# Late residual of two batches spread over the fill of an expert stage, and masks built behind the first power

## The chip, the cores and the metric

The kernel runs on one core of a Trainium2 chip. A core has a matrix engine (TensorE, PE in the profile), a vector engine (VectorE, DVE), an activation engine (ScalarE, ACT), a general engine (GpSimd, POOL), and a queue that issues transfers (SyncE, SP). Each engine runs its own instructions in order, and engines wait for each other by semaphores. The metric is the device time of one execution in microseconds (us). A wait in front of an instruction holds everything that is queued behind it on the same engine.

## What is computed

The input `x` is 16 batches of 512 tokens with 256 features. Two blocks follow, each with a residual:

```
x = x + layernorm(attn(layernorm(x)))      # a gated delta rule over 16 heads
x = x + layernorm(ffn(layernorm(x)))       # a mixture of 8 experts, 2 chosen for each token
```

The second block is the one that matters here:

```
V = x @ Wv.T + bv
r = V @ Wg.T + bg                          # router, 8 scores a token
c = sqrt(sum(pv * pv)) / sqrt(8)           # pv = V times 8 projections for each expert
s = ln(r) + sigmoid(alpha) * ln(c)
w, sel = softmax(top 2 of s)
delta = sum over the 2 chosen experts of w * (silu(V @ W1.T + b1) @ W2.T + b2)
out = x + layernorm(V + delta)
```

## The kernel before

The kernel has three stages: a norm of the input, the attention (the longest, up to about 4441 us), and the experts (`phase_experts`, from line 1548 on). Between the attention and the experts all engines meet at a barrier. The sum of the attention lies in SBUF, in the tile `acc`: 4 chunks of 128 tokens for each batch.

For batches 0 to 13 the residual of the attention (`x + layernorm(...)`) is made while the attention still runs. Batches 14 and 15 (`EARLY` is 14) get theirs in the expert stage; this is the "late residual". Its steps are, with the engine of each: `l_x` (SP loads the batch's x, 512 KB), `x_bn0` (VectorE, statistics of 4 chunks), `x_mv0` and `x_ve0` (VectorE, mean and variance), `x_rs0` (GpSimd, the power -1/2), `x_sh0` (VectorE, a shift), `x_y1` (ScalarE, the norm applied to 4 chunks in place) and `x_x1` (VectorE, x added). Then batch 14 or 15 is ready for what every batch goes through.

The expert stage is a pipeline written out by hand. `EXPERT_ORDER` names every step with a lag. `body(t)` issues slot t: for a step with lag k it issues the work of batch t - k, and within the slot the steps of all batches are issued in the order of the list. As each engine takes its instructions in this order, the list fixes the queue of every engine. The largest lag is 6, so there are 22 slots (0 to 21). Slot 0 holds no compute, slots 1 to 5 fill the pipeline, and slots 16 to 21 drain it.

What every batch goes through, with the lag of each step:
- The second norm: `x_bn1`, `x_mv1`, `x_ve1`, `x_rs1` (a power on GpSimd), `x_sh1`, all of lag 1; `x_xf` of lag 2 on ScalarE; `x_turn` of lag 2 (transposes on PE); `x_xT` of lag 3 (eviction on ScalarE).
- Hidden layer: `h_mm0` and `h_mm1` (lag 3, PE), `h_th`, `h_z` (ScalarE), `h_s` (VectorE).
- Router: `q_mm` (PE), `q_b`, `q_sq`, `q_c2` (lag 3); `q_cn` (lag 4, a power on GpSimd that holds it for 5.4 us); the `r_` steps (lag 4), among them `r_rstd`, a power on GpSimd; `t_max` (lag 4) and the other `t_` steps (lag 5) up to `t_we`; `w_turn` and `w_mm` on PE (lag 5); `w_hw0`, `w_hw1` on VectorE.
- Values: `w_V0` (lag 4) and `w_V1` (lag 5), 8 matmuls each on PE into the banks `e_ob`; `w_b`, `w_out` on PE (lag 5).
- The end: `o_bn`, `o_mv`, `o_ve`, `o_rs` (a power), `o_sh`, then `o_n0` (lag 5) and `o_n1` (lag 6) on ScalarE, which empty the banks `e_ob`; `o_sum` (GpSimd, lag 6) adds `acc`, and `o_store` writes out. `w_V0` of a batch waits for `o_n0` of the batch before, and `w_V1` for `o_n1`, as they write the same banks.

`settle` (line 256) is an addition of one element on VectorE that stands ahead of some steps and reads nothing that matters.

Before slot 0, SP issues five loads of weights (`load_weights`), and GpSimd builds masks and constants (`build_masks`, nine instructions, each waiting for the one before). Their readers wait for a semaphore: `t_max` of batch 0 (slot 4) and `w_mm` of batch 0 (slot 5).

In the order of before, the late residual's steps stand at the head of the list with lag 0: in slots 14 and 15 they come before everything else on their engines, and are issued as one chain. `x_bn1` (lag 1) of the same batch follows in the next slot.

Of the kernel before, what the change touches and what calls it, by code (L numbers as in the profile page):

```python
# [32 lines left out]
NB, T = 16, 512  # L33
# [40 lines left out]


EXPERT_ORDER = """
    l_x x_bn0.0 x_mv0.0 x_ve0.0 x_rs0.0 x_sh0.0 x_y1.0 x_x1.0 o_sh1.6 t_idx.5 o_n1.6 t_gap.5 t_idxf.5 t_e2.5
    t_hot.5 t_den.5 t_sh0.5 q_cn.4 w_V1.5 h_th1.4 t_sh1.5 t_w.5 t_we.5 x_bn1.1 h_s0.4 w_turn.5 x_xT.3 w_T.5 h_z1.4
    r_sum.4 h_mm0.3 x_mv1.1 r_mean.4 w_b0.5 w_mm.5 o_sum.6 r_cen.4 r_cen2.4 w_b1.5 w_hw0.5 w_hw1.5 r_var.4 q_mm.3
    x_xf.2 w_out0.5 x_ve1.1 r_vare.4 r_rstd.4 q_b.3 q_sq.3 h_s1.4 w_out1.5 x_rs1.1 q_c2.3 o_bn0.5 r_n0.4 o_mv0.5  # L80
    r_n1.4 h_th0.3 o_ve0.5 r_score.4 h_z0.3 o_rs0.5 o_bn1.5 x_turn.2 h_mm1.3 r_bias.4 o_mv1.5 o_sh0.5 o_ve1.5
    o_store.6 o_rs1.5 x_sh1.1 t_max.4 o_n0.5 w_V0.4
""".split()


def lags_of(order):
# [109 lines left out]
def active(i, n):  # L196
    return not isinstance(i, int) or 0 <= i < n
# [427 lines left out]
EARLY = 14  # L625
# [922 lines left out]
def phase_experts(nc, c, a, w_dram, acc, out):  # L1548

    with Phase(nc) as ctx:  # L1550
# [66 lines left out]
        def load_weights():  # L1617
            for name, dst, src in loads:
                sp.dma_start(dst, src).then_inc(s_w[name], 16)
# [21 lines left out]
        def load(i, p):  # L1641
            if (yield "l_x"):
                s.need(sp, i - EARLY - 2, "x_x1")
                s.loaded(sp.dma_start(x_in[p][:], a["x"][bass.ds(i, 1)].rearrange("a p c d -> p (a c) d")), f"x_in{p}")

        def normed(dst, src, k, m):
            return act.activation(dst, src, ACT.Identity, bias=shift[:, k, m:m + 1], scale=rstd[:, k, m:m + 1])  # L1647
# [25 lines left out]
        def late_residual(i, p):  # L1673


            n = i - EARLY
            tiles = acc[:, bass.ds(i * CH, CH), :]
            if (yield "x_bn0"):
                s.need(dve, n - 1, "x_mv0")
                for m in range(CH):  # L1680
                    ins = dve.bn_stats(stats[:, 0, m, :], tiles[:, m, :])
                s.done(ins, "x_bn0")
            yield from spreads(i, n, 0, slice(0, CH), ["x_bn0"], "x_mv0", "x_ve0", "x_rs0", "x_sh0", "x_y1")
            if (yield "x_y1"):
                s.need(act, n, "x_sh0")
                for m in range(CH):
                    ins = normed(tiles[:, m, :], tiles[:, m, :], 0, m)
                s.done(ins, "x_y1")
            if (yield "x_x1"):
                s.need(dve, n, "x_y1")  # L1690
                s.need_dma_of(dve, n, "x_in", n % 2)
                s.done(dve.tensor_tensor(tiles, tiles, x_in[p][:], ALU.add), "x_x1")

        def norm_x(i, p):
            tiles = acc[:, bass.ds(i * CH, CH), :]
            if (yield "x_bn1"):
                s.need(dve, i - 1, "x_mv1")
                s.need(dve, i - EARLY, "x_x1")
                for m in range(CH):
                    ins = dve.bn_stats(stats[:, 1, m, :], tiles[:, m, :])  # L1700
                s.done(ins, "x_bn1")
            yield from spreads(i, i, 1, slice(0, CH), ["x_bn1"], "x_mv1", "x_ve1", "x_rs1", "x_sh1", "x_xf")
            if (yield "x_xf"):
                s.need(act, i, "x_sh1")
                s.need(act, i - 1, "x_turn")
                for m in range(CH):
                    ins = normed(xf[:, m, :], tiles[:, m, :], 1, m)
                s.done(ins, "x_xf")
            if (yield "x_turn"):
                s.need(pe, i, "x_xf")  # L1710
                free(pe, i, "x_turn")
                for k in range(KT):
                    for m in range(CH):
                        ins = pe.transpose(turn[k][:, m * P:(m + 1) * P], xf[:, m, k * P:(k + 1) * P], c["ident"][:])  # L1714
                s.done(ins, "x_turn")
            if (yield "x_xT"):
                s.need(act, i, "x_turn")
                s.need(act, i - 2, "q_mm", "h_mm1", "w_V1")
                for k in range(KT):
                    ins = act.copy(xT[p][:, k, :], turn[k][:])  # L1720
                s.done(ins, "x_xT")

        def router_products(i, p):
            if (yield "q_mm"):
                s.need(pe, i, "x_xT")
                free(pe, i, "q_mm")
                if i == 0:
                    pe.wait_ge(s_w["made"], 16)
                for m in range(CH):
                    for k in range(KT):  # L1730
                        ins = pe.matmul(rb[:, m * NR:(m + 1) * NR], xT[p][:, k, m * P:(m + 1) * P], wrx[:, k, :],  # L1731
                                        start=k == 0, stop=k == KT - 1)
                s.done(ins, "q_mm")
            if (yield "q_b"):
                s.need(dve, i, "q_mm")
                s.need(dve, i - 2, "r_score")
                s.need(dve, i - 1, "q_sq")
                r = rb[:, 0:CH * NR].rearrange("p (c n) -> p c n", n=NR)
                bias = rowb[:].unsqueeze(1).broadcast_to([P, CH, NR])
                dve.tensor_tensor(rv[p][:, :, 0, :], r[:, :, 0:E], bias[:, :, 0:E], ALU.add)  # L1740
                s.done(dve.tensor_tensor(pv[:], r[:, :, E:NR], bias[:, :, E:NR], ALU.add), "q_b")
            if (yield "q_sq"):
                s.need(act, i, "q_b")
                s.need(act, i - 1, "q_c2")
                s.done(act.activation(pv2[:].rearrange("p c e n -> p c (e n)"), pv[:], ACT.Square, scale=PP ** -0.5), "q_sq")
            if (yield "q_c2"):
                s.need(dve, i, "q_sq")
                s.need(dve, i - 1, "q_cn")
                s.done(dve.tensor_reduce(c2[:], pv2[:], AX.X, ALU.add), "q_c2")
            if (yield "q_cn"):  # L1750
                s.need(pool, i, "q_c2")
                s.need(pool, i - 2, "r_score")
                s.done(pool.tensor_tensor(rv[p][:, :, 1, :], c2[:],  # L1753
                                          c["half"][:].unsqueeze(1)[:, :, 0:E].broadcast_to([P, CH, E]), ALU.pow),
                       "q_cn")

        def hidden(i, p, m):
            if (yield f"h_mm{m}"):
                s.need(pe, i, "x_xT")
                free(pe, i, f"h_mm{m}")  # L1760
                if i == 0:
                    pe.wait_ge(s_w["made"], 16)
                for k in range(KT):
                    ins = pe.matmul(hb[m][:], w1x[:, k, m * P:(m + 1) * P], xT[p][:, k, :], start=k == 0,  # L1764
                                    stop=k == KT - 1)
                s.done(ins, f"h_mm{m}")
            if (yield f"h_th{m}"):
                s.need(act, i, f"h_mm{m}")
                s.need(act, i - 1, f"h_s{m}")
                s.done(act.activation(hth[:, m, :], hb[m][:], ACT.Tanh, bias=b1h[:, m:m + 1], scale=0.5), f"h_th{m}")  # L1770
            if (yield f"h_z{m}"):
                s.need(act, i, f"h_mm{m}")
                s.need(act, i - 1, f"h_s{m}")
                s.done(act.activation(hz[:, m, :], hb[m][:], ACT.Identity, bias=b1c[:, m:m + 1]), f"h_z{m}")
            if (yield f"h_s{m}"):
                s.need(dve, i, f"h_z{m}", f"h_th{m}")
                s.need(dve, i - 2, "w_out1")
                s.done(dve.scalar_tensor_tensor(hw[p][:, m, :], hth[:, m, :], 1.0, hz[:, m, :], ALU.add, ALU.mult),
                       f"h_s{m}")
# [173 lines left out]
        def body(t):  # L1953
            threads = []
            for lag in range(E_LAGS + 1):
                i, p = t - lag, (t + lag) % 2
                if active(i, NB):
                    threads += [(thread, lag) for thread in
                                ([load(i, p), late_residual(i, p)] if i >= EARLY else []) + [norm_x(i, p), router_products(i, p), hidden(i, p, 0), hidden(i, p, 1),
                                 route(i, p), values(i, p, 0), values(i, p, 1), finish(i, p, 0), finish(i, p, 1),  # L1960
                                 leave(i, p)]]
            issue_slot(E_LAG, threads)
# [2 lines left out]
        dve.memset(still[:], 0.0).then_inc(s_still, 1)  # L1965
        dve.wait_ge(s_still, 1)
        load_weights()
        build_masks()
        for t in range(NB + E_LAGS):
            body(t)  # L1970

        for p in range(2):
            sp.wait_ge(s.sem(f"y_out{p}"), 16 * NB // 2)
# [44 lines left out]
```

## Time and profile before

| | us |
|---|---|
| three runs | 4772.99, 4779.81, 4781.04 |
| median | 4779.81 |
| the profiled execution | 4777.68 |
| its span, first to last instruction | 4776.2 |
| expert stage within the span | from 4442.6 to the end |
| busy, of the span | PE 98%, VectorE 87%, ScalarE 71%, GpSimd 66% |

A row in order of time gives: start in us from the span's start, length in us, engine, line of the kernel, operation, what it writes and reads with the shapes, how many instructions are merged; in brackets, how long the engine was idle before and what released it. A row of stretches gives: from and to, length, busy time and count of PE, of PE's weight loads, VectorE, ScalarE and GpSimd, then the granted TensorE clock as a share of 2.4 GHz (0.50 is the lower level of 1.2 GHz), the DMA engines' busy share and the GB/s.

Many steps share a helper's line: L1647 is every norm on ScalarE (x_xf, x_y1, o_n0, o_n1, told apart by the tile written: `e_xf`, `acc`, `e_yo`), L1666 every power of x_rs and o_rs (4 columns for x_rs, 2 for o_rs), L1669 every shift, L1663 every x_ve and o_ve, L1658 every x_mv and o_mv. L1808 is r_rstd, L1753 q_cn, L1692 x_x1, L1681 x_bn0, L1764 h_mm, L1908 w_V, L1714 x_turn, L1627 the first mask, L1948 o_sum, L1790 r_sum, L1896 w_hw.

### The profile page before, as it was taken

The page shows a single profiled execution, that of the slowest core. Times are in us where ns is not written, and L with a number is a line of the kernel's source. Part 1 is how long each engine was busy: PE and PEld are TensorE (multiplying, and loading weights), DVE is VectorE, ACT ScalarE, POOL GpSimd, SP SyncE. Part 2 cuts the span into 40 slices and gives each one's busy share as a digit, 9 for nine tenths or more (in the row PEclk, how much of TensorE's full clock was granted, in tenths as well). Part 3 has the DMA queues.
Part 4 walks back from the last instruction along what each step waited for, and adds up shares of the span by engine and source line. Part 5 has one row for each costly group of instructions (what it writes and reads, how often), then busy time and mean ns, then how long its engine had stood idle before and what let it go on. Part 6 is the DMA issues. An engine that isn't in the chain of part 4 may idle for free. (4 is left out here: it accounts for less than half of the span.)

```text
span 4776.2 us, 140986 instructions
## 1 busy us (share of the span) xinstructions
PE 4666.4 (98%) x44336; PEld 3735.3 (78%) x44336; DVE 4140.4 (87%) x9914; ACT 3397.6 (71%) x10287; POOL 3153.8 (66%) x4511
## 2 busy tenths in 40 slices
PE   6999999999999999999999999999999999999797
PEld 4788888888888888888888888888888888888565
DVE  6888888888888888888888888888888889998576
ACT  5777777777777777777777777777777777777443
POOL 5666666666666666666666666666666667777565
PEclk9999999999999999999999999999999999999899
DMA  5111111111111111111111111111111111211010
GB/s 179 48 33 44 33 53 35 41 43 41 46 33 44 33 53 33 44 36 48 46 33 44 33 52 33 44 33 50 40 39 43 34 53 42 61 46 44 20 40 32
DMA packets 206732, 212.94 MB, mean 45 GB/s; under 512 B 17218, under 2 KB 180180, under 8 KB 206036
## 3 DMA queue, kind: packets, MB, share of 16 engines
q1 hardware_dynamic: 206036, 204.06, 13.8%
q8 instruction: 388, 6.36, 0.5%
q14 instruction: 308, 2.52, 0.2%
HBM read 186.31 MB, written 17.70 MB: 43 GB/s over the span
## 5 line engine op out<-in xcount | busy, mean ns | idle before, releaser
L1015 DVE SCALAR_TENSOR_TENSOR cv<-ps_a,wqkv,cv 128x511 f32<-128x511 f32 (+2 forms) x1536 | 1145.6, 746 | 182.1 <-ACT cv L1008 161.9
L1220 POOL TENSOR_TENSOR bm<-bat,mask 128x256 f16<-128x256 f32 x1536 | 1032.2, 693 | 0.6
L1000 PE MATMUL ps_a<-xin,wqkv 128*128 128x512 f32 x2048 | 1001.9, 612 | 3.0 <-PEq L109 1.5
L1270 ACT ACTIVATE m<-b 128x256 f16<-128x256 f32 x1536 | 596.7, 388 | 376.5 <-PE b L1265 376.4
L1008 ACT ACTIVATE cv<-ps_a,wqkv 128x512 f32<-128x512 f32 x512 | 352.2, 688 | 553.4 <-PE ps_a L1000 553.2
L1281 DVE TENSOR_TENSOR tt<-tt,b 128x256 f16<-128x256 f16 x1536 | 635.2, 414 | 116.0 <-PE b L1276 115.6
L1323 ACT CAST tt<-bu 128x256 f16<-128x256 f32 x1536 | 578.3, 376 | 1.0 <-PE b L1276 0.4
L1455 PE MATMUL ps_a<-wout,yT 128*128 128x256 f32 x2048 | 547.7, 390 | 0.5 <-ACT yT L1449 0.5
L1000 PEld LDWEIGHTS ps_a<-xin,wqkv 128*128 128x128 f32 x2048 | 349.7, 191 | 250.7 <-issue 250.7
L1148 PE MATMUL ps_b<-wgate,xin 128*128 128x256 f32 x2048 | 494.9, 384 | 0.2 <-DVE vtok L1171 0.2
L1197 DVE SCALAR_TENSOR_TENSOR bat<-ps_a,w,dec 128x256 f32<-128x256 f32 x1024 | 435.5, 477 | 40.4 <-DVE w L1067 22.6
L1215 POOL TENSOR_TENSOR tt<-bat,first 128x512 f16<-128x512 f32 x256 | 297.2, 1161 | 258.9 <-PE b L1302 258.8
L1276 PE MATMUL b<-m,tt 128*128 128x64 f16 x6144 | 432.4, 193 | 2.7 <-ACT m L1270 2.5
L1265 PE MATMUL b<-tt,bm 128*128 128x64 f16 x6144 | 432.5, 193 | 1.8 <-DVE tt L1281 1.6
L1318 PE MATMUL bu<-tt,m 128*128 128x64 f16 x6144 | 430.5, 192 | 2.5 <-ACT m L1270 1.7
L1276 PEld LDWEIGHTS b<-m,tt 128*128 128x128 f16 x6144 | 347.9, 98 | 90.6 <-issue 42.1
L1148 PEld LDWEIGHTS ps_b<-wgate,xin 128*128 128x128 f32 x2048 | 369.2, 190 | 40.1 <-DVE vtok L1171 0.4
L1265 PEld LDWEIGHTS b<-tt,bm 128*128 128x128 f16 x6144 | 327.8, 98 | 87.8 <-issue 45.4
L1071 POOL TENSOR_TENSOR kend<-w,dec 128x8 f32<-128x8 f32 x128 | 26.9, 210 | 554.9 <-ACT dec L1120 554.9
L1455 PEld LDWEIGHTS ps_a<-wout,yT 128*128 128x128 f32 x2048 | 359.8, 191 | 33.8 <-ACT yT L1449 0.7
L1426 POOL TENSOR_TENSOR rms<-rms,minus_half 128x2 f32<-128x2 f32 x512 | 359.1, 701 | 40.1
L1391 PE MATMUL co<-uu,bat 128*128 128x128 f32 x2048 | 374.9, 275 | 0.1
(258 smaller groups left out, 12232.4 us busy)
## 6 DMA issues: line engine op xcount, KB each, us to landing
xin<-xT_scratch SPq DMA_DIRECT2D x128, 512.0 KB, 4.0
grow<-g_scratch SPq DMA_DIRECT2D x256, 256.0 KB, 4.6
gam<-g_scratch SPq DMA_DIRECT2D x256, 96.0 KB, 2.8
n_x<-in_x SPq DMA_DIRECT2D x16, 512.0 KB, 4.1
xT_scratch<-acc SPq DMA_DIRECT2D x16, 512.0 KB, 4.9
out_y<-e_yo SPq DMA_DIRECT2D x16, 512.0 KB, 2.6
gate_tok<-in_x SPq DMA_DIRECT2D x56, 128.0 KB, 2.9
wqkv<-in_w_qkv SPq DMA_DIRECT2D x32, 128.0 KB, 3.1
```

The costliest lines, as they stand in the source:

```text
L1000: ins = pe.matmul(ps[:], wqkv[:, k, j * P:(j + 1) * P], xin[p][:, k, :], start=k == 0, stop=k == KT - 1)
L1015: s.done(dve.scalar_tensor_tensor(y[:, r:], ps[:, 0:T - r], tap[:, j, TAPS - 1 - r:TAPS - r], y[:, r:], ALU.mult, ALU.add), f"a_tap{j}{r}")
L1148: ins = pe.matmul(ps_b[:, m * 2 * DV:(m + 1) * 2 * DV], xin[p][:, k, t], wg[:, k, :], start=k == 0, stop=k == KT - 1)
L1197: ins = dve.scalar_tensor_tensor(bat[:, p:p + 2, u, :], ps[:, n * 2 * P:(n + 1) * 2 * P] .rearrange("p (q t) -> p q t", q=2), col(w1[p], u ...
L1220: s.done(pool.tensor_tensor(half_of(bm[:, l, units(g), :], l, 1), half_of(bt[:, units(g), :], l, 1), half_of(c["mask"][:, l, :].unsqueeze( ...
L1265: ins = pe.matmul(half_bank(bank, l)[:, k], bm[:, l, u, :], half_of(tt[:, 0], l, 0)[:, u], start=True, stop=True)
L1270: s.done(act.mul(half_of(m1[:, l, units(g), :], l, 0), half_bank(bank, l), -1.0), f"b_Me{l}{g}")
L1276: ins = pe.matmul(half_bank(bank, l)[:, k], tt[:, 1, u, :], half_of(m1[:, l], l, 0)[:, u], start=True, stop=True)
L1281: s.done(dve.tensor_tensor(even, even, half_bank(bank, l), ALU.add), f"b_Ve{l}{g}")
L1318: ins = pe.matmul(half_bank(bu, l)[:, k], m1[:, l, u, :], half_of(tt[:, 1], l, 1)[:, u], start=True, stop=True)
L1323: s.done(act.copy(half_of(tt[:, 1, units(g), :], l, 1), half_bank(bu, l)), f"b_Ue{l}{g}")
L1455: ins = pe.matmul(ps_a[m % 2][:, 0:D], yT[:, h, :], wo[:, h, :], start=h == 0, stop=h == 1)
```

## The change

The order list loses the late residual's steps at its head, and gets them near its end with lags 0 to 3: `x_sh0.2 x_y1.2 x_x1.3 x_bn0.0 x_mv0.1 x_ve0.1 x_rs0.1`, between `x_sh1` and `t_max`; `l_x` keeps its place. `body` no longer issues `load` and `late_residual` for batches 14 and 15 in their own slots. It issues batch 14 as if it were batch 1 of the pipeline and batch 15 as if it were batch 3 (`LATE_FROM` is 1, and two slots lie between them). So batch 14 has l_x and x_bn0 in slot 1, x_mv0, x_ve0 and x_rs0 in slot 2, x_sh0 and x_y1 in slot 3, x_x1 in slot 4; batch 15 has the same in slots 3, 4, 5 and 6. `build_masks` is called behind the body of slot 1, that is behind the first x_rs1 on GpSimd.

```diff
@@ -74,13 +74,16 @@
 EXPERT_ORDER = """
-    l_x x_bn0.0 x_mv0.0 x_ve0.0 x_rs0.0 x_sh0.0 x_y1.0 x_x1.0 o_sh1.6 t_idx.5 o_n1.6 t_gap.5 t_idxf.5 t_e2.5
+    l_x o_sh1.6 t_idx.5 o_n1.6 t_gap.5 t_idxf.5 t_e2.5
     t_hot.5 t_den.5 t_sh0.5 q_cn.4 w_V1.5 h_th1.4 t_sh1.5 t_w.5 t_we.5 x_bn1.1 h_s0.4 w_turn.5 x_xT.3 w_T.5 h_z1.4
     r_sum.4 h_mm0.3 x_mv1.1 r_mean.4 w_b0.5 w_mm.5 o_sum.6 r_cen.4 r_cen2.4 w_b1.5 w_hw0.5 w_hw1.5 r_var.4 q_mm.3
     x_xf.2 w_out0.5 x_ve1.1 r_vare.4 r_rstd.4 q_b.3 q_sq.3 h_s1.4 w_out1.5 x_rs1.1 q_c2.3 o_bn0.5 r_n0.4 o_mv0.5
     r_n1.4 h_th0.3 o_ve0.5 r_score.4 h_z0.3 o_rs0.5 o_bn1.5 x_turn.2 h_mm1.3 r_bias.4 o_mv1.5 o_sh0.5 o_ve1.5
-    o_store.6 o_rs1.5 x_sh1.1 t_max.4 o_n0.5 w_V0.4
+    o_store.6 o_rs1.5 x_sh1.1 x_sh0.2 x_y1.2 x_x1.3 x_bn0.0 x_mv0.1 x_ve0.1 x_rs0.1 t_max.4 o_n0.5 w_V0.4
 """.split()
+
+
+LATE_FROM = 1
@@ -1954,9 +1957,12 @@
                 i, p = t - lag, (t + lag) % 2
+                late = EARLY + (i - LATE_FROM) // 2
+                if EARLY <= late < NB and (i - LATE_FROM) % 2 == 0:
+                    threads += [(thread, lag) for thread in (load(late, late % 2), late_residual(late, late % 2))]
                 if active(i, NB):
                     threads += [(thread, lag) for thread in
-                                ([load(i, p), late_residual(i, p)] if i >= EARLY else []) + [norm_x(i, p), router_products(i, p), hidden(i, p, 0), hidden(i, p, 1),
+                                [norm_x(i, p), router_products(i, p), hidden(i, p, 0), hidden(i, p, 1),
@@ -1965,9 +1971,10 @@
         load_weights()
-        build_masks()
         for t in range(NB + E_LAGS):
             body(t)
+            if t == 1:
+                build_masks()
```

## Rows read from the trace of the kernel before

**Rows 1.** The page: busy us, share of the span and instructions of each engine

```profile
PE 4666.4 (98%) x44336; PEld 3735.3 (78%) x44336; DVE 4140.4 (87%) x9914; ACT 3397.6 (71%) x10287; POOL 3153.8 (66%) x4511
```

**Rows 2.** Busy time by stretch, from one r_rstd to the next

```profile
4503.90:4523.97 20.07, 19.18 (x83) 14.22 (x83) 13.49 (x66) 8.38 (x17) 11.75 (x7) 0.84 0.07 27
...
4592.52:4612.59 20.07, 19.18 (x84) 14.18 (x83) 13.49 (x66) 8.38 (x17) 11.74 (x7) 0.84 0.07 27
4612.59:4630.98 18.39, 17.50 (x82) 12.88 (x82) 13.49 (x66) 8.38 (x17) 11.73 (x7) 0.91 0.11 39
4630.98:4655.13 24.15, 18.34 (x82) 12.94 (x82) 16.75 (x78) 10.49 (x21) 12.76 (x7) 0.86 0.17 59
4655.13:4679.22 24.09, 18.28 (x82) 12.88 (x82) 16.75 (x78) 10.45 (x21) 12.76 (x7) 0.86 0.06 23
4679.22:4695.94 16.72, 15.83 (x82) 11.53 (x82) 13.49 (x66) 8.38 (x17) 11.76 (x6) 1.00 0.08 32
```

**Rows 3.** Order of time, VectorE, late residual of batch 14 in slot 14

```profile
4636.78 1.38 DVE L1681 BATCH_NORM_STATS2 e_stats<-acc 128x6 f32<-128x256 f32 x4
...
4639.95 0.20 DVE L1669 SCALAR_TENSOR_TENSOR e_shift<-e_mv,e_rstd 128x4 f32<-128x4 f32 x1 [1.12 <-POOL e_rstd L1666]
4642.29 1.23 DVE L1692 TENSOR_TENSOR acc<-acc,e_x 128x1024 f32<-128x1024 f32 x1 [2.14 <-ACT acc L1647]
```

**Rows 4.** Order of time, ScalarE, x_y1 of batch 14

```profile
4640.19 2.07 ACT L1647 ACTIVATE acc<-acc,e_shift,e_rstd 128x256 f32<-128x256 f32 x4 [2.85 <-DVE e_shift L1669]
```

**Rows 5.** Order of time, PE, w_V1 in slot 14

```profile
4644.79 3.75 PE L1908 MATMUL e_ob<-e_wv,e_xT 128*128 128x256 f32 x8 [5.34 <-ACT e_yo L1647]
```

**Rows 6.** Order of time, GpSimd and VectorE at the stage's start

```profile
4442.64 0.53 POOL L1627 MEMSET e_we<- 128x512 f32 x1 [2.33 <-POOLq L109]
...
4446.16 1.04 POOL L1666 TENSOR_TENSOR e_rstd<-e_rstd,minus_half 128x4 f32<-128x4 f32 x1
4449.86 1.01 POOL L1666 TENSOR_TENSOR e_rstd<-e_rstd,minus_half 128x4 f32<-128x4 f32 x1 [2.67 <-DVE e_rstd L1663]
...
4444.73 0.17 DVE L1663 TENSOR_SCALAR e_rstd<-e_mv 128x4 f32<-128x4 f32 x1
```

**Rows 7.** Order of time, PE in the fill, slots 3 and 4

```profile
4463.80 2.82 PE L1764 MATMUL e_t<-e_xT,e_made 128*128 128x512 f32 x4
...
4474.42 1.06 PE L1714 MATMUL e_t<-ident,e_xf 128*128 128x128 f32 x8 [2.27 <-issue]
```

**Rows 8.** Busy time by stretch, in the fill

```profile
4464.00:4466.00 2.00, 2.00 (x4) 0.77 (x3) 0.00 (x0) 0.00 (x0) 2.00 (x1) 0.58 0.00 0
4471.00:4477.00 6.00, 3.73 (x23) 2.70 (x23) 4.70 (x34) 1.78 (x4) 5.72 (x3) 1.00 0.00 1
```

**Rows 9.** Order of time, three engines at the end of slot 5

```profile
4492.52 1.02 ACT L1647 ACTIVATE e_yo<-e_ob,e_shift,e_rstd 128x256 f32<-128x256 f32 x2 [2.56 <-DVE e_shift L1669]
...
4493.73 3.65 PE L1908 MATMUL e_ob<-e_wv,e_xT 128*128 128x256 f32 x16
...
4492.55 0.15 DVE L1669 SCALAR_TENSOR_TENSOR e_shift<-e_mv,e_rstd 128x4 f32<-128x4 f32 x1
```

**Rows 10.** Order of time, VectorE and GpSimd in slots 4 and 5

```profile
4466.88 0.22 DVE L1790 TENSOR_REDUCE e_total<-e_rv 128x8 f32<-128x64 f32 x1 [3.63 <-POOL e_rv L1753]
...
4485.48 1.28 DVE L1896 TENSOR_TENSOR e_hw<-e_hw,e_t 128x512 f32<-128x512 f32 x2 [4.67 <-PE e_t L1891]
...
4474.15 5.42 POOL L1753 TENSOR_TENSOR e_rv<-e_c,half 128x32 f32<-128x32 f32 x1
```

**Rows 11.** Order of time, VectorE, o_sh1 of batch 1 behind slot 6

```profile
4513.52 0.20 DVE L1669 SCALAR_TENSOR_TENSOR e_shift<-e_mv,e_rstd 128x2 f32<-128x2 f32 x1 [0.41 <-POOL e_rstd L1666]
```

**Rows 12.** Order of time, GpSimd beside VectorE

```profile
4498.78 2.36 POOL L1948 TENSOR_TENSOR e_yo<-e_yo,acc 128x1024 f32<-128x1024 f32 x1
4639.88 5.43 POOL L1753 TENSOR_TENSOR e_rv<-e_c,half 128x32 f32<-128x32 f32 x1
...
4499.06 2.10 DVE L256 TENSOR_TENSOR e_still<-e_still 1x1 f32<-1x1 f32 x1
```

## The prediction, made before the changed kernel was run

> **What bounds the kernel now.** I read the page's busy shares first, and only to see that they do not answer the question: PE is busy 98% of the span [rows 1], but that is the mean over a long attention stage that this change leaves alone. The edit lies in the last stage, from about 4442.6 us to the end. So the second view is the busy time per stretch, cut at each start of r_rstd, which stands once in every slot. A full slot costs 16.72 us, with PE busy for 15.83 of it at a granted clock of 1.00 [rows 2]: PE sets the pace there, and its only hole is just under a microsecond. Two stretches stand out. They are 24.15 and 24.09 us long, at a mean clock of 0.86 [rows 2], and they are the slots in which batches 14 and 15 get their late residual. Third, the order of instructions by engine in one of them says why: on VectorE x_sh0 waits 1.12 us for the power on GpSimd, x_x1 waits 2.14 us for ScalarE [rows 3], ScalarE runs x_y1 for 2.07 us [rows 4] in front of the o_n1 of an older batch, and w_V1 on PE, which needs that o_n1, starts after 5.34 us of idleness [rows 5]. Its 8 matmuls then take 3.75 us, where 16 take 3.65 us in an undisturbed place [rows 5, 9]: the pause also sent the clock to 1.2 GHz.
>
> **The removal.** Without the chain at their head, both slots are like any other: 24.15 - 16.72 = 7.43 us and 24.09 - 16.72 = 7.37 us, together **-14.80 us**. What becomes the bound is PE again, as in the slot right behind them, which took 16.72 us at clock 1.00 [rows 2]. No data dependency can bring the wait back: x_bn1 of batch 14 needs an x_x1 that will be some ten slots old.
>
> **The masks.** GpSimd builds the masks from 4442.64 us on, and the first power (x_rs1 of batch 0) starts behind them at 4446.16 us, though VectorE had its input ready at 4444.73 + 0.17 us [rows 6]. Released by its input it would start at about 4444.98 us, so the first chain of the fill (x_sh1, x_xf, x_turn, x_xT, h_mm) starts 1.2 us earlier. What is next on that queue is x_rs1 of batch 1, which begins at 4449.86 us after 2.67 us of idleness [rows 6]. The masks take 3.5 us and would then stand from about 4446.0 to 4449.5 us. Batch 1's input comes at about 4449.4 us, because x_bn0 of batch 14 (1.4 us) now stands ahead of it while the ScalarE release is 1.2 us earlier. So the masks just fit, and x_xf of batch 1 is queued behind x_xT of batch 0 anyway. Is all of the 1.2 us kept? PE runs the fill at 1.2 GHz until somewhere in 4464 to 4466 us (mean clock 0.58 there) [rows 8], in the middle of h_mm1 of batch 0, which took 2.82 us [rows 7]. If the clock rises at the same moment of the run and not 1.2 us earlier, then 1.2 us more of work is done at half speed, and half of it is lost. The ends are 0.6 and 1.2 us; I take the cautious one, **-0.6 us**, and keep the other for the range.
>
> **The residual in the fill.** The steps cost what they cost before; the question is what stands beside each. Batch 14: x_bn0 in slot 1, x_mv0/x_ve0/x_rs0 in slot 2, x_sh0/x_y1 in slot 3, x_x1 in slot 4. Batch 15: the same in slots 3, 4, 5 and 6.
> - Slots 1 to 3 on VectorE: 1.38 us for each x_bn0 [rows 3] and 0.6 us for x_mv0 and x_ve0. VectorE idles 3.63 us before r_sum of batch 0 [rows 10]; hidden. x_y1 of batch 14 (2.07 us) falls into the time in which ScalarE waits for the second half of h_mm1, which itself runs 2.82 us [rows 7]; hidden.
> - Slot 4: x_x1 (1.23 us), x_mv0 and x_ve0 put about 1.8 us in front of t_max of batch 0. Behind it queue the t_ steps, r_sum and w_hw0; the last waits 4.67 us for PE [rows 10]. x_rs0 of batch 15 lands in GpSimd's queue ahead of q_cn of batch 1, which now starts at 4474.15 us [rows 10] and would start about 3.3 us later, behind a wait for VectorE. It ends at about 4482.9 us instead of 4479.6, r_sum to r_cen2 follow in some 1.2 us, and w_hw0 is due at 4485.48 us: hidden, with about 1.4 us left. That is the thinnest cover of the fill; gone, it costs what it exceeds.
> - **End of slot 5:** here it is not hidden. In ScalarE's order x_y1 of batch 15 stands in front of o_n0 of batch 0. It needs x_sh0, which VectorE can give only behind x_sh1, done at 4492.70 us [rows 9]. So x_y1 runs from about 4492.87 to 4494.94 us, and o_n0, which began at 4492.52 us [rows 9], begins at about 4494.85: 2.33 us late. PE's w_V0 needs it; it began at 4493.73 us on the heels of h_mm1 4493.73 - 4493.54 = 0.19 us behind o_n0's end [rows 9], of which I count 0.05 as slack and the rest as the release. **+2.28 us**, kept, since PE is the bound from here on. The ends are 2.0 (if the power or the eviction overlaps a little better) and 4.1 us (if the clock falls in this hole and 3.65 us of w_V0 and w_V1 run half as fast for their first half). I take 2.28: the nearest pause, 2.27 us ahead of an x_turn, left the clock at 1.00 [rows 7, 8], while the one of 5.34 us did not.
> - Slot 6: x_x1 of batch 15 puts 1.15 us in front of t_max; VectorE waited 0.41 us for a power there [rows 11], so o_sh1 is 0.75 us late, and o_n1 still meets w_V1, which stands behind 1.8 us of w_V0. At nothing; if the cover is gone, at most 0.75 us.
> - SP: two loads of 512 KB move from slots 14 and 15 into slots 1 and 3, behind the five weight loads, with no wait of their own. Their first reader is x_x1 in slot 4, 25 us later. At nothing.
>
> **A page against the row.** x_x1 ran for 1.23 us at 4642.29 us while q_cn held GpSimd from 4639.88 us for 5.43 us [rows 3, 12]: no slowing. A one-element addition of VectorE, though, took 2.10 us beside o_sum, GpSimd's large addition from 4498.78 us on [rows 12]. The Trainium skill (GPSIMD Engine Reference, 1. Specifications) has GpSimd's access to SBUF shared with VectorE, with contention from VectorE instructions that read two SBUF inputs. It speaks against moving x_x1 beside a busy GpSimd; q_cn's rows do not agree with it, o_sum's do. By it, x_x1 of batch 15 in slot 6, beside a q_cn of 5.43 us, would end some 4 us later.
>
> **The clock's own losses.** Two slots in some five are longer although nothing in their order differs: 20.07 us (clock 0.84), then 18.39 us (0.91), and both lengths recur: a slot of 20.07 us stands at 4503.90 and again at 4592.52 us [rows 2]. A pair costs 20.07 + 18.39 - 2 x 16.72 = 5.0 us. The trace of before has two such pairs; a third would have been due at 4592.52 + 88.62 = 4681.1 us, behind the disturbed slots, and did not come. After the change some 13 undisturbed slots of this stage stand in a row; at 88.62 us from pair to pair, two or three fit. Where the first falls depends on how the fill ends against the clock, and the fill ends 1.7 us later. With the first pair some slots later than now there are two, as now: I take 0, with -5.0 (one) and +5.0 (three) as ends.
>
> **The sum.** -14.80 - 0.6 + 2.28 = **-13.1 us**. The profiled execution took 4777.68 us (span 4776.2 and 1.48 around it), so 4764.6 us by its own time. It lies 2.1 us below the median of the three runs, which spread over 8 us; against the median the forecast is 4779.81 - 13.1 = 4766.7, and I write **4766 us**, 0.29% less. About 0.2%, 9.6 us, is what a measurement of this kernel can tell from no change.
>
> **The rivals.**
> - Three pairs of slow slots. For it: the recurrence after 88.62 us; against it: the new end of the fill, and the drain that begins before a late third pair is through. -13.1 + 5.0 gives 4771 us.
> - The hole at the end of slot 5 lets the clock fall. For it: the 5.34 us pause; against it: the 2.27 us one. +1.8 us: 4768 us. The Trainium skill (TensorE: Matmul & The Clock Gate, HAM oscillation) tells how idle gaps of PE send its clock back down, each return costing slow work again.
> - x_x1 held up by GpSimd in slot 6: q_cn has 5.43 us, some 4 us of it reach w_V1 through o_sh1 and o_n1: 4770 us. Against it: the 1.23 us beside q_cn.
> - The residual's price is paid in the fill: each batch's chain again delays PE by its 7.4 us, as three covers fail at once. 4779 us. Against it: waits of 3.63 and 4.67 us on VectorE in those slots.
> - **Slower:** the holes of slots 3 to 5 keep PE at 1.2 GHz. PE starts the stage at that level and leaves it only in 4464 to 4466 us [rows 8]. Each microsecond of PE's work at the low level loses half a microsecond; the gain of 13.1 us is eaten from 26 us of added low clock on, somewhat over one and a half slots, and two full slots (2 x 15.83 us) give 4766 + 15.8 = 4782 us; with the run's spread up to 4790. Against it: even the slots with the pause of 5.34 us kept a mean clock of 0.86 [rows 2].
>
> **How the numbers follow.** Forecast 0.58; three pairs 0.22; clock falls in slot 5 0.06; x_x1 held up 0.04; paid in the fill 0.05; slower 0.05. Faster is the forecast and the clock case: 0.64. Within 0.2%: three pairs, x_x1 held up and paid in the fill: 0.31. Slower 0.05. The range goes down to 4758 (no cost in slot 5, the whole 1.2 us, one pair fewer: 2.3 + 0.6 + 5.0) and up to 4775 (three pairs, and the clock case with the spread of the runs, 5.0 + 1.8 + 2).
>
> **What would show it.** The stretches of slots 14 and 15 at 16.72 us (or the lengths of a clock pair), with no wait of PE for o_n1; the first power at about 4445.0 us and masks behind it; PE's first transposes 1.2 us earlier; a new wait of some 2.2 us of w_V0 for ScalarE's o_n0 near 4493 to 4496 us, and no other new wait in slots 3 to 6; two pairs of slow slots. Wrong, if w_hw0 or w_turn waits for VectorE in slot 5, if the power of batch 1 waits for the masks by more than 0.2 us, or if three pairs appear.

## The result and the profile after

| | before, us | after, us |
|---|---|---|
| median (18 runs each) | 4778.62 | 4768.24 |
| lowest to highest | 4772.73 to 4782.10 | 4762.06 to 4770.97 |
| profiled execution, its span | 4777.68, 4776.2 | 4766.18, 4764.8 |

The ratio is 0.9979, with a 95% interval of 0.9973 to 0.9985: about 10 us less, 0.2%. The interval lies wholly below 1, so there is a gain, but it is no larger than the 0.2% that the prediction named as what can be told from no change. The forecast was 4766 us with a range of 4758 to 4775.

First the busy time by stretch, cut as in [rows 2] from one r_rstd to the next (it now stands on line 1811): the last two slots of the fill, then slots 6 and 7, a pair of slow slots, and slots 14 and 15.

```profile
4467.78:4485.38 17.60, 14.44 (x68) 9.50 (x68) 11.09 (x59) 6.55 (x13) 9.30 (x5) 0.90 0.00 0
4485.38:4507.72 22.34, 19.41 (x82) 13.95 (x82) 13.36 (x67) 10.21 (x21) 11.94 (x7) 0.85 0.06 25
4507.72:4525.14 17.42, 16.34 (x85) 11.73 (x84) 14.54 (x67) 8.37 (x17) 12.73 (x6) 1.00 0.08 31
4525.14:4541.59 16.45, 15.56 (x80) 11.26 (x79) 13.49 (x66) 8.38 (x17) 11.73 (x6) 1.00 0.08 33
...
4575.04:4595.11 20.07, 19.17 (x84) 14.19 (x83) 13.49 (x66) 8.37 (x17) 11.73 (x7) 0.84 0.06 27
4595.11:4613.49 18.38, 17.48 (x82) 12.91 (x82) 13.49 (x66) 8.38 (x17) 11.73 (x6) 0.91 0.07 30
...
4630.22:4646.94 16.72, 15.82 (x82) 11.53 (x82) 13.50 (x66) 8.37 (x17) 11.75 (x6) 1.00 0.08 32
4646.94:4663.67 16.73, 15.84 (x80) 11.54 (x80) 13.26 (x66) 8.37 (x17) 11.76 (x6) 0.98 0.08 33
```

The two stretches of 24.15 and 24.09 us of [rows 2] are 16.72 and 16.73 us long. What the fill pays is in the second row: 22.34 us, where the trace of before has 16.72 (4487.18 to 4503.90 us). The first row is longer too, 17.60 against 15.90 us before; but batch 0's r_rstd now stands 25.49 us behind the first load of weights, where before it stood 28.64 behind it. Slots 6 and 7 take 17.42 + 16.45 = 33.87 us instead of 2 x 16.72, 0.43 us more. There are two pairs of slow slots, as before; the second stands at 4663.67 us.

The instructions in order of time show where the second row and the 0.43 us come from: ScalarE and PE at the end of slot 5, then GpSimd and VectorE at the end of slot 6.

```profile
4492.69 2.07 ACT L1650 ACTIVATE acc<-acc,e_shift,e_rstd 128x256 f32<-128x256 f32 x4 [4.34 <-DVE e_shift L1672]
4494.67 1.90 ACT L1650 ACTIVATE e_yo<-e_ob,e_shift,e_rstd 128x256 f32<-128x256 f32 x4
...
4495.81 5.38 PE L1911 MATMUL e_ob<-e_wv,e_xT 128*128 128x256 f32 x16 [2.04 <-ACT e_yo L1650]
...
4513.27 1.68 POOL L1669 TENSOR_TENSOR e_rstd<-e_rstd,minus_half 128x2 f32<-128x2 f32 x1 [1.03 <-DVE e_rstd L1666]
...
4513.17 1.22 DVE L1695 TENSOR_TENSOR acc<-acc,e_x 128x1024 f32<-128x1024 f32 x1
...
4516.38 1.97 PE L1911 MATMUL e_ob<-e_wv,e_xT 128*128 128x256 f32 x8 [0.19 <-ACT e_yo L1650]
```

In [rows 9] ScalarE began o_n0 at 4492.52 us and PE began w_V at once. Now x_y1 of batch 15 (`acc`) stands between, o_n0 (`e_yo`) begins at 4494.67, and PE waits 2.04 us for it. Its 16 matmuls then take 5.38 us instead of 3.65. A smaller loss stands below it: while x_x1 runs on VectorE from 4513.17 us, the power o_rs1 on GpSimd takes 1.68 us, o_n1 is late, and w_V1 waits 0.19 us.

Two stretches around that wait show PE's clock in the third column from the end:

```profile
4494.00:4496.00 2.00, 0.18 (x1) 0.22 (x2) 0.70 (x7) 2.00 (x5) 2.00 (x1) 0.98 0.01 4
4496.00:4499.00 3.00, 3.00 (x8) 2.38 (x8) 2.16 (x10) 1.24 (x4) 3.00 (x2) 0.50 0.03 5
```

PE idled through most of the first at 2.4 GHz, and when its work came the clock was at 1.2 GHz.

At the stage's start GpSimd does the power first and the masks behind it; compare [rows 6].

```profile
4444.62 1.02 POOL L1669 TENSOR_TENSOR e_rstd<-e_rstd,minus_half 128x4 f32<-128x4 f32 x1 [4.67 <-DVE e_rstd L1666]
4445.60 0.52 POOL L1630 MEMSET e_we<- 128x512 f32 x1
...
4449.29 1.03 POOL L1669 TENSOR_TENSOR e_rstd<-e_rstd,minus_half 128x4 f32<-128x4 f32 x1 [0.27 <-DVE e_rstd L1666]
```

The power of batch 1 waits for VectorE, not for the masks.

### The profile page after: what moved, and what is told of

Read it like the earlier page. It is cut to its first block and busy times, and to the rows that moved or that the text cites. A ratio compares the mean times of both kernels' runs of the same rounds, so it can differ in the third digit from the quotient of the medians.

```text
span 4764.8 us, 140986 instructions
## 1 busy us (share of the span) xinstructions
PE 4663.5 (98%) x44336; PEld 3733.5 (78%) x44336; DVE 4138.5 (87%) x9914; ACT 3394.4 (71%) x10287; POOL 3150.5 (66%) x4511
```

## The experiments

Two theories stood against each other. The first: the residual's two slots give 14.8 us, x_y1 in front of o_n0 costs a hole (idle time of PE) in slot 5, x_x1 beside o_rs1 0.43 us, and the masks nothing that lasts; the rest of the fill's differences is the clock's, and differs from one execution to the next. The second: the masks bring several microseconds, and the long slots of the fill (17.60 and 22.34 us) are a fixed price of the change.

The times of all kernels; each group of runs has its own runs of before:

| kernel | median, us | before in its group, us | ratio (95% interval) |
|---|---|---|---|
| masks_only | 4777.77 | 4777.91 | 1.0000 (0.9991 to 1.0009) |
| residual_only | 4766.41 | 4777.91 | 0.9975 (0.9965 to 0.9984) |
| y1_early | 4765.45 | 4777.91 | 0.9978 (0.9968 to 0.9988) |
| y1_x1_early | 4765.70 | 4777.91 | 0.9974 (0.9965 to 0.9983) |
| after_again | 4767.16 | 4778.41 | 0.9978 (0.9969 to 0.9987) |
| no_residual | 4764.86 | 4778.41 | 0.9974 (0.9963 to 0.9984) |
| late_from_3 | 4767.47 | 4778.41 | 0.9984 (0.9974 to 0.9993) |
| masks_first_y1_x1 | 4766.21 | 4778.41 | 0.9975 (0.9965 to 0.9984) |
| y1_x1_again | 4763.30 | 4779.57 | 0.9972 (0.9962 to 0.9982) |
| after_third | 4766.56 | 4779.57 | 0.9977 (0.9968 to 0.9986) |

### The two halves of the change

masks_only is the kernel before with

```diff
-        build_masks()
         for t in range(NB + E_LAGS):
             body(t)
+            if t == 1:
+                build_masks()
```

> The kernel before with the masks alone moved behind slot 1. Theory: the first power starts some 1.2 us earlier and PE's first transposes with it; after the clock has risen 0.6 to 1.2 us of that is left, so 4777 to 4778 against 4778.6 us, within the noise of a timing, and visible only in the trace. The late residual's two stretches stay at 24.1 us each. Rival (the fill's larger gain of 3.1 us in the changed kernel up to batch 0's r_rstd comes from the masks themselves): stage start to batch 0's r_rstd 25.5 us instead of 28.6 in any execution, and about 3 us less in all.

Measured: no difference, 4777.77 against 4777.91 us. PE's first transposes stand 4451.87 - 4446.16 = 5.71 us behind the first load of weights, where before they stood 4449.56 - 4442.64 = 6.92 behind it: the 1.2 us is there. GpSimd and PE in order of time:

```profile
4448.50 1.02 POOL L1666 TENSOR_TENSOR e_rstd<-e_rstd,minus_half 128x4 f32<-128x4 f32 x1 [4.42 <-DVE e_rstd L1663]
4449.47 0.52 POOL L1627 MEMSET e_we<- 128x512 f32 x1
...
4476.21 3.25 PE L1764 MATMUL e_t<-e_xT,e_made 128*128 128x512 f32 x4
...
4490.23 5.35 PE L1925 MATMUL e_ob<-e_w,e_hw 128*128 128x256 f32 x16
```

But h_mm1 of batch 1 takes 3.25 us instead of 1.88, and w_out 5.35 instead of 3.67: the clock is low in them. At batch 0's r_rstd this execution is 2.6 us ahead of the one of before (26.01 us from the first load, against 28.64), as the rival expected; at batch 2's it is 0.8 us behind (62.02 against 61.26). The masks' gain on the first chain is real and is not seen in the time; a gain or loss of up to about 4 us lies within the interval.

residual_only is the changed kernel with that edit undone:

> The changed kernel with the masks put back ahead of slot 0. Theory: nearly the whole gain is here: two stretches of 24.1 us become 16.7 (-14.8), a hole of about 2.0 us of PE in front of w_V0 at the end of slot 5, 0.4 us in slot 6, so some -9 to -12 us against before (the changed kernel: -10.4), a microsecond more or less than the changed kernel. Rival: the masks carry several microseconds; then this one lies at -7 us or less. First power again about 3.5 us behind the first mask.

Measured: 4766.41 us, 11.5 under its group's before, so the whole gain is here. The start of its fill is that of before (28.63 us from the first load to batch 0's r_rstd, before 28.64), and the hole in slot 5 stands in it as in the changed kernel: w_V0 waits 2.04 us, and the 16 matmuls of w_V0 and w_V1 take 5.38.

```profile
4496.07 5.38 PE L1911 MATMUL e_ob<-e_wv,e_xT 128*128 128x256 f32 x16 [2.04 <-ACT e_yo L1650]
```

Neither kernel shows the several microseconds that the second theory gave to the masks.

### The hole and its cause

y1_early moves two names in the order of the changed kernel:

```diff
-    x_xf.2 w_out0.5 x_ve1.1 r_vare.4 r_rstd.4 q_b.3 q_sq.3 h_s1.4 w_out1.5 x_rs1.1 q_c2.3 o_bn0.5 r_n0.4 o_mv0.5
-    r_n1.4 h_th0.3 o_ve0.5 r_score.4 h_z0.3 o_rs0.5 o_bn1.5 ...
-    o_store.6 o_rs1.5 x_sh1.1 x_sh0.2 x_y1.2 x_x1.3 ...
+    x_xf.2 w_out0.5 x_ve1.1 r_vare.4 r_rstd.4 q_b.3 q_sq.3 h_s1.4 w_out1.5 x_rs1.1 q_c2.3 x_sh0.2 o_bn0.5 r_n0.4 o_mv0.5
+    r_n1.4 h_th0.3 o_ve0.5 r_score.4 h_z0.3 x_y1.2 o_rs0.5 o_bn1.5 ...
+    o_store.6 o_rs1.5 x_sh1.1 x_x1.3 ...
```

> The changed kernel with x_sh0 ahead of o_bn0 and x_y1 behind h_z0 in the order, so that in slot 5 ScalarE does x_y1 of batch 15 while it waits for o_n0's input. Theory (x_y1 ahead of o_n0 makes the hole): o_n0 of batch 0 starts right behind its shift, the 2.04 us wait of w_V0 is gone, and the kernel gains 2.0 us or more over the changed one: 4764 to 4766 us. Rival 1 (the clock's fall around slot 5, 1.5 us in w_out and 1.7 us in w_V, is caused by the hole): gain 3.7 us or more in every execution. Rival 2 (another wait is just behind): w_V0 now waits for something else and the gain is under 0.5 us.

Measured: the hole is gone. ScalarE and PE at the end of slot 5:

```profile
4491.49 1.02 ACT L1650 ACTIVATE e_yo<-e_ob,e_shift,e_rstd 128x256 f32<-128x256 f32 x2 [2.12 <-DVE e_shift L1672]
...
4485.05 5.23 PE L1928 MATMUL e_ob<-e_w,e_hw 128*128 128x256 f32 x16
...
4492.70 3.65 PE L1911 MATMUL e_ob<-e_wv,e_xT 128*128 128x256 f32 x16
```

ScalarE waits for o_n0's shift with x_y1 already done, w_V0 follows without a wait, and its matmuls run at full clock. The slow w_out ahead of it (5.23 us, in the changed kernel 5.20) is still there, so that part is not the hole's doing; w_V's 1.73 us is. The median is 4765.45 us; its interval does not part it from the changed kernel.

y1_x1_early also takes x_x1 from its place and puts it behind h_s0:

```diff
-    t_hot.5 t_den.5 t_sh0.5 q_cn.4 w_V1.5 h_th1.4 t_sh1.5 t_w.5 t_we.5 x_bn1.1 h_s0.4 w_turn.5 ...
+    t_hot.5 t_den.5 t_sh0.5 q_cn.4 w_V1.5 h_th1.4 t_sh1.5 t_w.5 t_we.5 x_bn1.1 h_s0.4 x_x1.3 w_turn.5 ...
```

> As the one before, and x_x1 too is moved, from in front of t_max to behind h_s0, so that it no longer runs beside o_rs1. Theory (x_x1 with its two SBUF inputs slows GpSimd's power: o_rs1 1.68 instead of 0.70 us, w_V1 0.43 us late): o_rs1 of batch 1 takes 0.70 us again, slots 6 and 7 together take 33.45 us apart from the clock's own losses, 0.4 us less than y1_early. Rival (the 0.43 us is VectorE's delay of o_sh1 by x_x1's own 1.15 us): the same gain, but o_rs1 stays at 1.7 us; or x_x1 now delays r_sum and w_hw0 by 0.2 us and more.

Measured: o_rs1 of batch 1 takes 0.70 us again, and slots 6 and 7 are 20.06 and 18.39 us, a plain pair of the clock without the 0.43 us. In y1_x1_again, the same kernel in another execution, that power takes 0.70 us too and slot 6 is 16.72 us long.

```profile
4511.11 0.70 POOL L1669 TENSOR_TENSOR e_rstd<-e_rstd,minus_half 128x2 f32<-128x2 f32 x1 [1.65 <-DVE e_rstd L1666]
```

The time does not show the gain: 4765.70 us.

late_from_3 asks whether the hole belongs to x_y1's place or to the end of the fill:

```diff
-LATE_FROM = 1
+LATE_FROM = 3
```

> The changed kernel with the late residual two slots later: batch 14 in slots 3 to 6, batch 15 in slots 5 to 8. x_y1 then stands ahead of o_n0 twice, at the ends of slots 5 and 7. Theory (each x_y1 ahead of an o_n0 costs PE 2.0 us of waiting, each x_x1 ahead of t_max in a full slot 0.4): two holes of some 2.0 us, in slots 5 and 7, and the time 2.0 + 0.4 us above the changed kernel, 3 to 4 us with the clock: 4769 to 4772 us. Rival (the hole comes from the end of the fill, not from x_y1's place): one hole, at slot 5, and no more time than the changed kernel.

Measured: two holes of 2.04 us, in slots 5 and 7, and two smaller ones of w_V1 a slot behind each.

```profile
4498.43 5.38 PE L1911 MATMUL e_ob<-e_wv,e_xT 128*128 128x256 f32 x16 [2.04 <-ACT e_yo L1650]
...
4519.14 1.96 PE L1911 MATMUL e_ob<-e_wv,e_xT 128*128 128x256 f32 x8 [0.34 <-ACT e_yo L1650]
...
4536.82 3.69 PE L1911 MATMUL e_ob<-e_wv,e_xT 128*128 128x256 f32 x16 [2.04 <-ACT e_yo L1650]
...
4555.70 1.96 PE L1911 MATMUL e_ob<-e_wv,e_xT 128*128 128x256 f32 x8 [0.19 <-ACT e_yo L1650]
```

The hole is x_y1's. Behind the second one the matmuls took 3.69 us: a wait of the same length did not bring the clock down this time. The time does not show a price of the second hole: 4769 to 4772 us were expected, the median is 4767.47, 0.3 us above the changed kernel's in this group, and the ratio 0.9984 is 0.0006 above (about 3 us), with intervals that overlap.

no_residual bounds what the residual costs in the fill. It leaves out the late residual of batches 14 and 15 with its loads, so its output is another:

```diff
-                    threads += [(thread, lag) for thread in (load(late, late % 2), late_residual(late, late % 2))]
+                    pass
-                s.need(dve, i - EARLY, "x_x1")
```

> The changed kernel without the late residual of batches 14 and 15 (left out with its loads; these two batches go on without it). It bounds what the residual can still cost. Theory (in the fill it costs a hole of 2.04 us with the slow matmuls behind it, and 0.43 us): no wait of w_V0 for o_n0 at the end of slot 5, slots 6 and 7 together 33.45 us apart from pairs, 2.5 us and up to 4 with the clock under the changed kernel: 4763 to 4766 us. Rival (the fill hides all but nothing, its steps cost much more than that by holding VectorE and GpSimd): 4760 us or less.

Measured: 4764.86 us, 2.3 us under the changed kernel in the same group. There is no hole, but there are three pairs of slow slots, where the changed kernel's first trace had two; its first pair begins at the first full slot:

```profile
4485.31:4505.37 20.06, 19.17 (x84) 14.18 (x83) 13.50 (x66) 8.37 (x17) 11.71 (x7) 0.84 0.07 27
4505.37:4523.76 18.39, 17.50 (x82) 12.89 (x82) 13.49 (x66) 8.37 (x17) 11.72 (x6) 0.91 0.08 29
```

### What differs from one execution to the next

after_again and after_third are the changed kernel unaltered.

> The changed kernel unaltered, in another execution, beside the other kernels of this group. Theory (the losses of the clock in the fill and the places of the pairs of slow slots depend on how an execution stands to the clock, not on the change): the 2.04 us wait of w_V0, the 0.43 us of slot 6 and the two stretches of 16.7 us where 24.1 stood come out the same to 0.05 us; the lengths of the fill up to batch 0's r_rstd (25.5 us), of slot 4 to 5 (17.60) and of slot 5 to 6 (22.34) differ by one to three us, and the pairs stand at other slots. Rival (they are fixed by the program): all lengths come out the same again. Time 4766 to 4769 us.

> The changed kernel unaltered, for comparison with the reordered residual on the same chip: 4766 to 4769 us, w_V0's wait of 2.04 us again, w_V behind it 5.4 us where the clock falls in the hole and 3.7 us where it doesn't.

Measured: w_V0's wait is 2.04 us in both, and w_V takes 5.38 us in both. In after_third:

```profile
4491.08 5.35 PE L1928 MATMUL e_ob<-e_w,e_hw 128*128 128x256 f32 x16
4501.07 5.38 PE L1911 MATMUL e_ob<-e_wv,e_xT 128*128 128x256 f32 x16 [2.04 <-ACT e_yo L1650]
```

The other lengths move. From the first load to batch 0's r_rstd the three executions take 25.49, 27.47 and 27.31 us; slot 4 to 5 takes 17.60, 15.90 and 17.60; slot 5 to 6 takes 22.34, 20.67 and 22.35; from batch 2's r_rstd to batch 15's it is 227.24, 223.89 and 223.89, with two pairs, then, in both of the later ones, one pair and a third slow slot by itself. The whole stage is 322.5, 318.1 and 321.2 us long (before, one execution: 333.6). Slots 6 and 7 together take 33.87, 33.87 and 33.88 us. So the slow slots of the fill are not fixed by the program, but the hole is, and in these three the clock fell in it each time.

masks_first_y1_x1 is the reordered residual with the masks ahead of slot 0:

> The reordered residual (x_sh0, x_y1 and x_x1 where their engines wait) with the masks ahead of slot 0 as in the kernel before. Theory (masks are worth nothing that lasts: 1.2 us at the first power, taken back by the clock in the fill): the same time as with the masks moved, 4763 to 4766 us, and no wait of w_V0 for o_n0; the first power 3.5 us behind the first mask. Rival (the masks' 1.2 us last): 1.2 us more than with the masks moved.

Measured: 4766.21 us, just above the range expected, and no wait of w_V0. Its way from the first load to batch 0's r_rstd is 27.29 us, no longer than in two of the changed kernel's three executions, which have the masks behind slot 1 (27.47 and 27.31). Between that time and 4763.3 to 4765.7 us with the masks moved the intervals tell nothing apart.

y1_x1_again times the reordered residual in one group with the changed kernel:

> The reordered residual (x_sh0, x_y1 and x_x1 where their engines wait) once more, timed in one group with the changed kernel. Theory: the wait of w_V0 (2.04 us), the slow w_V behind it (1.73) and the 0.43 us of slot 6 are gone in every execution, 4.2 us; of these the clock takes some back, since without the hole a further pair of slow slots or a half of one fits in, 1.7 to 5 us: 1 to 3 us less than the changed kernel, an interval that still touches no difference. Rival: the whole 4.2 us show.

Measured: 4763.30 against 4766.56 us, ratios 0.9972 and 0.9977. The medians differ by 3.3 us, and the intervals overlap: the reordered kernel is likely the better one, which is not shown beyond the noise. In both of its traces the stretch from batch 2's r_rstd to batch 15's is 228.47 us, 1.2 to 4.6 us longer than in the changed kernel's, since one slow slot more or a pair fits in. So in these executions part of what the reordering saves in slots 5 and 6 (2.04 + 1.73 + 0.43 = 4.2 us) is given back there. That this follows from the hole's going is not shown: in y1_early, also without the hole, the stretch is 223.87 us.

The stretch from batch 1's r_rstd to batch 2's prices the whole hole, apart from the clock's other losses. Two with the hole (after_third, after_again) and, behind each, one without it (y1_x1_again, before):

```profile
4490.62:4512.97 22.35, 19.41 (x82) 13.90 (x82) 13.37 (x67) 10.22 (x21) 11.75 (x6) 0.85 0.06 25
4490.32:4508.72 18.40, 17.51 (x82) 12.76 (x82) 14.70 (x68) 10.34 (x21) 12.04 (x7) 0.91 0.07 30
...
4491.02:4511.69 20.67, 17.73 (x82) 12.72 (x82) 13.36 (x67) 10.22 (x21) 11.75 (x7) 0.92 0.07 27
4487.18:4503.90 16.72, 15.82 (x80) 11.53 (x79) 13.50 (x66) 8.38 (x17) 11.76 (x6) 0.98 0.08 33
```

In the first two w_out ahead of the place was slow (5.35 and 5.23 us), in the others it took 3.67. The hole makes a difference of 3.95 us in both cases. It holds for the other traces within 0.02 us: 22.34 (changed kernel, late_from_3) against 18.41 (y1_early, masks_first_y1_x1, masks_only), and 20.66 (residual_only) against 16.73 (y1_x1_early). Only no_residual stands aside, as its first pair begins here. In the seven traces without the hole w_V of slot 5 took 3.64 or 3.65 us, in the five with it 5.38: the slow w_V is the hole's.

## Why the prediction came out as it did

The time, 4768.24 us, lies 2 us above the forecast and within its range; the sum held in its main term and missed in three others, all on the same side. Part of the closeness is luck: the forecast was reckoned from a median of three runs, 4779.81 us, and over 18 runs the kernel before has 4778.62. From there -13.1 us would have given 4765.5, and the miss is 2.7 us, a quarter of the gain.

- **The removal, -14.80 us: right.** The two slots became 16.72 and 16.73 us. From batch 2's r_rstd to batch 15's the trace gives 227.24 instead of 241.60 us: -14.36, which is -14.80 and the 0.43 us of slots 6 and 7, with the same two pairs.
- **The masks, -0.6 us: too much, as far as the time tells.** The steps were right (the first power at the input, batch 1's power not held up, PE's first transposes 1.2 us earlier). That the clock takes back part of it was foreseen, that it takes back all was not: masks_only gave 4777.77 against 4777.91 us, and its h_mm1 and w_out ran at the low clock, and what it had won by batch 0's r_rstd was gone by batch 2's. This rests on an interval of 0.0009 either way, so -0.6 itself is not excluded.
- **End of slot 5, +2.28 us: the wait was right, the price was not.** The hole is 2.04 us. The step that failed is "I take 2.28: the nearest pause, 2.27 us ahead of an x_turn, left the clock at 1.00". The clock fell in or right behind a hole of 2.04 us, and w_V took 5.38 us: together 2.04 + 1.73 = 3.8 us (3.9 by the stretches), near the upper end of 4.1 that the prediction gave. This was a rival (clock falls in slot 5, 4768 us, 0.06), priced well and rated too low: it came in the changed kernel's three traces, in residual_only and at the first hole of late_from_3, five of six holes. The length of one pause in one execution was a poor guide to the clock: it fell behind that very pause ahead of x_turn in seven of the twelve traces, the changed kernel's first among them, which is the long slot of 17.60 us.
- **Slot 6, nothing: mis-sized.** 0.43 us, with a new wait of w_V1 that the signs had ruled out; below the bound of 0.75, and by another way than the delay of o_sh1 alone: the power o_rs1 took 1.68 instead of 0.70 us. It was GpSimd that was held up, by 1 us, and x_x1 took its 1.22 us. The Trainium skill (GPSIMD Engine Reference, 1. Specifications) has contention of GpSimd with VectorE instructions that read two SBUF inputs; this power's rows agree with it, which the prediction had doubted because of q_cn's. The rival of 4 us did not come.
- **The rest of the fill: right in its waits.** x_rs0 ahead of q_cn cost nothing: w_hw0 still waited 3.22 us for PE. The slot of 17.60 us there is not the residual's: masks_only has it too, and after_again, with the residual, has 15.90.
- **The clock's pairs, two as before: right for this execution,** but the changed kernel had fewer in its two others, and three came where the residual was left out.

With the measured sizes the sum is -14.8 + 3.8 + 0.4 = -10.6 us, beside a measured -10.4 (-11.3 and -13.0 in the later groups, so an agreement to 0.2 us is more than the measurement can carry). In the two profiled executions the fill up to batch 2's r_rstd is 4.17 us longer: 3.94 are the hole, and the rest cancels but for 0.23 (the start 3.15 us shorter, the next slot 1.70 longer, w_out and what stands about it 1.68). The forecast of a gain clear of 0.2% was on the edge: the missed price of the slow work behind the hole is the largest of the misses that brought it there.

## What to carry to other kernels

Moving a serial chain out of a full stage into the fill pays, by this case, if each moved step lands where its engine waits; look at every place in the queue of every engine, and at the one step that stands ahead of what the bound engine needs next. Price a new hole in front of the matrix engine with the slow work behind it, unless a row shows the clock holding at that very place. Where the clock's own losses differ by several microseconds between executions, compare waits and lengths of single instructions, not stages of one trace.

## What the runs showed of the hardware that was not expected

The length of a pause does not tell whether the clock falls. Behind waits of 2.04 us in front of w_V it fell five times of six (5.38 instead of 3.65 us). Behind the pause of 2.26 or 2.27 us ahead of the x_turn of slot 4 it fell in seven of the twelve traces (h_mm1 of batch 1 then takes 3.15 to 3.43 us) and not in the other five (1.88). It fell in the changed kernel's first trace and not in that of residual_only; PE in order of time, first the changed kernel:

```profile
4470.92 1.06 PE L1717 MATMUL e_t<-ident,e_xf 128*128 128x128 f32 x8 [2.26 <-issue]
4471.82 3.43 PE L1767 MATMUL e_t<-e_xT,e_made 128*128 128x512 f32 x4
```

and residual_only:

```profile
4474.55 1.07 PE L1717 MATMUL e_t<-ident,e_xf 128*128 128x128 f32 x8 [2.26 <-issue]
4475.45 1.88 PE L1767 MATMUL e_t<-e_xT,e_made 128*128 128x512 f32 x4
```

The clock fell beside a busy PE too: in the slow slots it was busy 19.17 of 20.07 us, at a mean clock of 0.84. The Trainium skill (TensorE: Matmul & The Clock Gate, Part 1) says that the clock is set by a monitor of activity that does not start with the kernel; the differing places of the slow slots in three executions of one program agree with that.

A power of 128x2 elements on GpSimd took 1.68 instead of 0.70 us beside a VectorE addition of two SBUF tensors, and 0.70 again when that addition stood elsewhere.
